# Batch rounds regrouped from twelve steps into six double steps, with the scores weighted in place

## What was changed

TensorE's round becomes six double steps. Each issues the scores of two units, the hop turns of both, whole-array work (turns, feed-forward products, router products), and then the value products of the same two units. The product with the decay is written over the decay, `scoresT` goes, and `decay` has four buffers. The value products of the pairs alternate between banks 4 and 5 and are turned within their bank. The lists of the other engines are written anew in the same double steps, and the statistics of the first two query tiles move into the round before.

```diff
+    DECAYS = 4
+    DOUBLES = UNITS // 2
...
-        decay = [place(HPT * 4 * P).rearrange("p (e c) -> p e c", e=HPT) for _ in range(3)]
-        scoresT = [place(HPT * 4 * P).rearrange("p (e c) -> p e c", e=HPT) for _ in range(2)]
+        decay = [place(HPT * 4 * P).rearrange("p (e c) -> p e c", e=HPT) for _ in range(DECAYS)]
...
+        def pair_bank(p):
+            return 4 + p % 2
...
 # ScalarE, unit_decay
-                    act.wait_ge(dve_a.sem, dve_a.done(r.b, ("mul", (u - 3) % UNITS), 1 if u < 3 else 0))
+                    act.wait_ge(pe_a.sem, pe_a.done(r.b, ("value", (u - DECAYS) % UNITS), 1 if u < DECAYS else 0))
...
 # VectorE, unit_weights
-                    dve.wait_ge(pe_a.sem, pe_a.done(ra.b, ("value", (u - 2) % UNITS), 1 if u < 2 else 0))
...
-                    nc.vector.tensor_tensor(scoresT[u % 2][:, :, 0:width], got[:, :, 0:width],
-                                            decay[u % 3][:, :, 0:width], ALU.mult).then_inc(
+                    d = decay[u % DECAYS][:, :, 0:width]
+                    nc.vector.tensor_tensor(d, got[:, :, 0:width], d, ALU.mult).then_inc(
                         dve_a.sem, dve_a.step(("mul", u)))
...
 # VectorE, the second and the fourth double step
+                if ra:
+                    two_weights(1)
+                if rp:
+                    value_means(0)
+                    stats_query(rp, 2)
+                    stats_query(rp, 3)
+                    value_means(1)
+                    norm_query(rp, 2)
+                    norm_query(rp, 3)
+                if rf:
+                    layer(rf, 0)
...
+                if rf:
+                    router(rf, 0)
+                if rp:
+                    gates_1()
+                if ra:
+                    two_weights(3)
+                    pair_sums(ra, 1)
+                if rf:
+                    layer(rf, 2)
+                    output(rf, 0)
+                if rp:
+                    gates_2()
...
 # TensorE
                 def turn_queries(t):
                     pe.wait_ge(dve_p.sem, dve_p.done(rp.b, ("norm", t)))
-                    pe.wait_ge(act_p.sem, act_p.done(rp.b, ("x", t - 1) if t else ("c", 1)))
...
+                    pe.wait_ge(act_p.sem, act_p.done(rp.b, (("c", 2), ("c", 3), ("x", 0), ("x", 2))[t]))
+                    turn(X_BANK[t], xq_norm[t % 2]).then_inc(pe_p.sem, pe_p.step(("x", t)))
...
+                for d in range(DOUBLES):
+                    if rp and d == 5:
+                        gate_stats()
                     if ra:
-                        scores(s)
...
+                        scores(2 * d)
+                        scores(2 * d + 1)
+                        hop_scores(2 * d)
+                        hop_scores(2 * d + 1)
+                    if d == 0:
+                        if rf:
+                            turn_back(rf, 3)
+                        if rp:
+                            turn_context(0)
+                        if rg:
+                            base(rg, 3)
+                        elif rp:
+                            turn_context(1)
+                    if rp and d == 1:
+                        turn_context(2)
+                        turn_context(3)
+                        turn_queries(0)
+                        turn_queries(1)
+                    if rp and d == 2:
+                        turn_queries(2)
+                    if ra and d in BACK:
+                        turn_back(ra, BACK[d])
+                    if d == 2:
+                        if rf:
+                            turn_ffn(rf, 0)
+                        if rp:
+                            turn_queries(3)
+                    if rf and d >= 3:
+                        base(rf, d - 3)
+                    if rf and d >= 2:
+                        routes(rf, d - 2)
+                    if ra:
+                        weigh(2 * d)
+                        weigh(2 * d + 1)
+                    if rp and d == 2:
+                        gates()
```

More of the change, by code:

```diff
@@ L346, in build @@
[L346 to L389, removed]
+        C_TURN, C_BANK = [0, 0, 1, 1], [4, 7, 6, 7]
+        X_TURN, X_BANK = [1, 1, 2, 2], [6, 7, 6, 6]
+        CENTER = [1, 1, 2, 3]
+        MIX_AT = 2 * P
+        BACK = {2: 0, 3: 1, 5: 2}
+        SCALE = [1, 2, 3, 4]
+        X1_B = [2, 3, 4, 5]
+        def at_step(table, d):
+            return [t for t in tiles if table[t] == d]
@@ new lines, in pair_bank @@
+        def pair_bank(p):
+            return 4 + p % 2
+        dve_p = Stage(sem("dve_p"), [(n, t) for t in (0, 1) for n in ("stats", "mean")] +
+                      [("norm", 0), ("norm", 1), ("vsum", 0), ("vmean", 0), ("stats", 2), ("mean", 2), ("stats", 3),
+                       ("mean", 3), ("vsum", 1), ("vmean", 1), ("norm", 2), ("norm", 3), ("vsum", 2), ("vmean", 2),
+                       ("vsum", 3), ("vmean", 3), "zi", "abs", "min", "logf", "cum", "a", "cmax", "maxlog"])
+        pe_p = Stage(sem("pe_p"), [("c", t) for t in tiles] + [("x", t) for t in tiles] + ["gates", "stats"])
@@ L391, in build @@
+        act_p = Stage(sem("act_p"), [(n, t) for t in (0, 1) for n in ("ln", "rstd")] + [("c", t) for t in tiles] +
+                      [("x", 0), ("x", 1)] + [(n, t) for t in (2, 3) for n in ("ln", "rstd")] +
+                      [("x", 2), ("x", 3), "gctx", "exp", "ln", "floor", "stats"])
+        pool_p = Stage(sem("pool_p"), [("center", t) for t in tiles])
         hop_loaded = [sem(f"hop_loaded{i}") for i in range(2)]
         pe_a_steps = []
[L393 to L396, removed]
@@ L413, in build @@
         NORM = ["minus", "ln", "rstd", "shift", "norm"]
[L414 to L437, removed]
@@ new lines, in build @@
+        LAYER = ["x1", "stats", "mean"]
+        dve_f_steps, act_f_steps, pe_f_steps = [[[], []] for _ in range(3)]
+        for d in range(1, DOUBLES + 1):
+            part = d // DOUBLES
+            if 3 <= d:
+                dve_f_steps[part] += [(n, d - 3) for n in ROUTER]
+            if d < 3:
+                dve_f_steps[part] += [(n, d - 1) for n in LAYER]
+            if d == 3:
+                dve_f_steps[part] += [(n, 2) for n in LAYER]
+            if 3 <= d:
+                dve_f_steps[part].append(("out", d - 3))
+            if d == 4:
+                dve_f_steps[part] += [(n, 3) for n in LAYER]
+            if 3 <= d:
+                act_f_steps[part].append(("exp", d - 3))
+            if 2 <= d < DOUBLES:
+                act_f_steps[part] += [(n, d - 2) for n in NORM]
+            if 3 <= d:
+                act_f_steps[part].append(("mixT", d - 3))
+            if 2 <= d < DOUBLES:
+                act_f_steps[part].append(("xT", d - 2))
+            if d == 2:
+                pe_f_steps[part].append(("turn", 0))
+            if 3 <= d:
+                pe_f_steps[part].append(("mix", d - 3))
+            if 3 <= d < DOUBLES:
+                pe_f_steps[part].append(("turn", d - 2))
+            if 3 <= d:
+                pe_f_steps[part].append(("base", d - 3))
+            if 2 <= d < DOUBLES:
+                pe_f_steps[part].append(("route", d - 2))
@@ L614, in run @@
                         load_hop(rp, 0, i)
[L615 to L642, removed]
@@ new lines, in run @@
+                if ra:
+                    load_hop(ra, 1, (0, 1))
+                    load_hop(ra, 1, (2, 3))
+                if rf:
+                    load_residual(rf, 1)
+                if ra:
+                    load_top(ra, 2)
+                if rg:
+                    store_out(rg, 3)
+                if ra:
+                    load_hop(ra, 2, (0, 1))
+                    load_hop(ra, 2, (2, 3))
+                    load_top(ra, 3)
+                    load_hop(ra, 3, (0, 1))
+                    load_hop(ra, 3, (2, 3))
@@ new lines, in run @@
+                if rf:
+                    load_residual(rf, 2)
+                    load_residual(rf, 3)
+                if rn:
+                    load_queries(rn)
+                    load_context(rn)
+                if rf:
+                    store_out(rf, 0)
+                if rp:
+                    if ra:
+                        load_hop(rp, 0, (0, 1))
+                        load_hop(rp, 0, (2, 3))
+                    sp.wait_ge(dve_p.sem, dve_p.done(rp.b, "cmax"))
+                    sp.dma_start(top_dram[rp.b, :, :], g_z[0:NH, :]).then_inc(top_stored, 16)
+                    load_top(rp, 0)
@@ L694, in mask_future @@
                     pool.wait_ge(act_a.sem, act_a.done(r.b, ("exp", u)))
-                    d = decay[u % 3]
+                    d = decay[u % DECAYS]
                     if u % 3 == 1:
@@ new lines, in center @@
+                def center(t):
+                    pool.wait_ge(dve_p.sem, dve_p.done(rp.b, ("vmean", t)))
+                    pool.wait_ge(pe_a.sem, pe_a.done(rp.b, ("value", UNITS - 1), 2))
+                    nc.gpsimd.tensor_tensor(values[rp.par][:, t, :, 0:VC],
```

(248 more changed lines are left out.)

331 lines of the change are left out of this document (92 added, 239 removed).

## What the kernel has to compute

```python
pos_emb = rpe[hops]                                   # hops is 512 x 512
log_D = log_fg_matrix + ig[:, :, None, :]             # causal, -inf above the diagonal
D = jnp.exp(log_D - max_log_D)
k_hop = jnp.einsum('bhvc,vmhc->bhvm', qh, pe)
qk = jnp.einsum('bhsd,bhtd->bhst', qh, k_scaled)
C = (qk + k_hop) * D
Cn = C / (normalizer + EPS)
h = Cn @ vh                                           # then a layer norm per head
...
logits = jnp.einsum('td,ed->te', xf, gate_w)          # top 2 of 10, of which 8 have experts
moe = jnp.einsum('ter,te,eor->to', z, ew, lora_B) * SCALING
out = jnp.einsum('td,od->to', xf, base_w) + base_b + moe
```

## The kernel as it stood

| | |
|---|---|
| median of 3 runs | 4,140.06 us |
| profiled execution, its own time | 4,142.75 us |
| span of the trace | 4,140.1 us |
| TensorE busy (share of span) | 3,396.8 us (82%) |
| VectorE busy | 2,543.8 us (61%) |
| ScalarE busy | 1,914.3 us (46%) |
| GpSimd busy | 2,038.2 us (49%) |
| mean granted TensorE clock | 0.896 |

### Its profile

One profiled execution on the slowest core, in us unless ns is written; L12 is line 12 of the kernel. 1 busy time (PEld: TensorE's weight loads), 2 busy tenths in 40 slices (PEclk: granted clock), 3 DMA queues, 4 the chain that ended last, 5 costly groups with the idle time before them and its releaser, 6 DMA issues.

```text
span 4140.1 us, 70527 instructions
## 1 busy us (share of the span) xinstructions
PE 3396.8 (82%) x24884; PEld 1957.5 (47%) x24884; DVE 2543.8 (61%) x5113; ACT 1914.3 (46%) x4609; POOL 2038.2 (49%) x2248
## 2 busy tenths in 40 slices
PE   4656556565766667666799999999999999999998
PEld 3434334333434444444455555555555555555554
DVE  4333334333434434434688888888888888888885
ACT  2323233232333333333556566666656666665664
POOL 4454554545555555555244444444444444444444
PEclk7777778777888888888899999999999999999999
DMA  7767776767888787887555555555555555555552
GB/s 217 220 214 230 225 238 215 235 215 226 255 257 256 243 261 252 255 258 239 181 160 160 170 158 174 163 157 168 162 167 157 171 167 158 167 165 168 152 152 76
DMA packets 409680, 814.15 MB, mean 197 GB/s; under 512 B 100314, under 2 KB 204762, under 8 KB 407284
## 3 DMA queue, kind: packets, MB, share of 16 engines
q1 hardware_dynamic: 303860, 453.05, 35.5%
q0 software_dynamic: 87040, 285.28, 22.6%
q10 hardware_dynamic: 18432, 71.31, 4.7%
HBM read 632.67 MB, written 176.69 MB: 195 GB/s over the span
## 4 chain that ended last, share of the span: by engine, by line
PE 76%; another core or an unknown queue 8%; DVE 7%; issue 4%; ACT 3%; DMA 2%; SPq 0%; POOL 0%; ACTq 0%; DVEq 0%
PE psum L1270 15%; PE psum L1410 11%; PE psum L1286 10%; PE psum L1353 8%; PE psum L1361 8%; PE psum L1377 8%; PE psum L1297 6%; PE psum L1428 3%; PE psum L1328 3%; PE psum L1412 3%; PE psum L1240 2%; DVE arena L522 2%; DVE arena L984 2%; DVE arena L510 1%
## 5 line engine op out<-in xcount | busy, mean ns | idle before, releaser
L683 POOL DMA_INDIRECT arena<-in_L_xattn_rpe_dram,arena x768 | 729.0, 949 | 594.4 <-PE psum L1270 292.4
L1270 PE MATMUL psum<-arena 128*128 128x128 f32 x4352 | 730.6, 318 | 285.2 <-ACT arena L513 100.0
L1270 PEld LDWEIGHTS psum<-arena 128*128 128x128 f32 x4352 | 565.7, 162 | 582.6 <-issue 421.8
L522 DVE COPY arena<-psum 128x416 f32<-128x416 f32 (+15 forms) x512 | 224.5, 441 | 854.2 <-remote 374.2
L1286 PE MATMUL psum<-arena 64*32 64x416 f32 (+7 forms) x8192 | 485.9, 469 | 269.0 <-issue 77.5
L522 ACT COPY arena<-psum 128x416 f32<-128x416 f32 (+15 forms) x512 | 199.4, 390 | 947.2 <-remote 426.4
L826 ACT ACTIVATE arena<-arena 128x512 f32<-128x512 f32 (+3 forms) x1024 | 503.7, 560 | 6.5 <-DMA arena<-gate_rows 5.7
L1410 PE MATMUL psum<-arena 128*128 128x512 f32 x1024 | 487.6, 603 | 0.0
L674 POOL DMA_INDIRECT arena<-in_L_xattn_rpe_dram,arena x320 | 302.6, 946 | 323.8 <-PE psum L1270 188.2
L1081 DVE TENSOR_TENSOR arena<-psum,arena 128x1024 f32<-128x1024 f32 (+1 forms) x384 | 397.8, 1042 | 88.3 <-PE psum L1361 82.4
L702 POOL TENSOR_SCALAR_AFFINE_SELECT arena<-arena 128x256 f32<-128x256 f32 x256 | 104.8, 409 | 682.4 <-ACT arena L826 579.4
(11 more groups left out here) (106 smaller groups left out, 4876.4 us busy)
## 6 DMA issues: line engine op xcount, KB each, us to landing
arena<-in_x_dram SPq DMA_DIRECT2D x256, 256.0 KB, 3.3
arena<-gate_rows SPq DMA_DIRECT2D x128, 512.0 KB, 4.3
arena<-in_x_dram SPq DMA_DIRECT2D x512, 64.0 KB
arena<-in_ctx_dram SPq DMA_DIRECT2D x32, 1024.0 KB, 7.6
out_dram<-arena SPq DMA_DIRECT2D x128, 256.0 KB, 2.3
arena<-in_L_xattn_rpe_dram,arena POOLq DMA_INDIRECT x1088
arena<-hop_products SPq DMA_DIRECT2D x128, 128.0 KB, 2.6
arena<-hop_products SPq DMA_DIRECT2D x128, 120.0 KB, 2.5
```

What stands on the lines that cost most here:

```text
L522: copy(hop_out[c][:, lo:lo + width], bank(3 + 2 * (v % 2) + i, width)).then_inc(*line.inc(o))
L683: nc.gpsimd.indirect_dma_start(out=rows[v][:, t, :], out_offset=None, in_=rpe[:, :], in_offset=bass.IndirectOffsetOnAxis(ap=here[:, t, v:v ...
L1270: last = nc.tensor.transpose(turn_bank(o)[:, q * P:(q + 1) * P], own[:, q * P:(q + 1) * P], ident)
```

## Expected

TensorE was taken to bound the batch rounds. From 4,140 us, fewer passages would save 120 to 135 us, less some 50 us of TensorE waiting: 4,055 us expected, range 3,985 to 4,120, with a 0.78 chance of faster by over 0.2%.

## Timing with the edit

Run time went up by 4.2%.

The changed kernel takes 4,312.01 us (median of 8 runs, 4,307.1 to 4,319.24) against 4,138.24 us of the kernel before (8 runs): a ratio of 1.0419, 95% interval 1.0408 to 1.0431. It is 174 us slower, where 85 us faster was forecast.

A forecast was written before the change was run, and what follows sets the result against it.

The forecast's parts named there:

- A passage between half-array and whole-array products costs 0.14 to 0.16 us, and 27 fewer give 3.8 to 4.3 us a round: TensorE's rounds: some 47 switches between product shapes a round become about 20, saving 120 to 135 us in all.
- TensorE will wait about 1.5 us a round: Allowance of some 50 us in all for TensorE waiting in the second double step, with four copy-bound turns against long VectorE lists.
- The likeliest way to a slower kernel is that value products wait for their weightings: Every double step: VectorE's ordered lists delay value products by over 0.8 us, giving 4,170 us; chance of slower 0.16.
- 90% was forecast: VectorE's 55 us of busy time a round would make it 90% busy in a round of 61.5 us.
- One buffer less and weighting in place change nothing: VectorE's products of scores and decay: neither edit removes VectorE time; a product takes 1,042 ns in the mean.

## Review

### Why the prediction was wrong

The kernel became 4.2% slower where about 2% faster was forecast. The main cause is new standing time of TensorE, 6.7 us in each round of 71.2, with 2.3 us more from products that ran at a lowered clock behind it; fewer changes between half-array and whole-array products gave only 3.6 us of that back. Shown by runs: with two pieces of VectorE's and ScalarE's lists put into another order, and TensorE's own list untouched, the kernel fell from 1.0419 to 1.0034 of the time before; with gate operations on three engines moved as well it reached 0.9930.

- *A passage between half-array and whole-array products costs 0.14 to 0.16 us, and 27 fewer give 3.8 to 4.3 us a round.* Right in kind and a little high in sum. The round's products took 65.8 us before and 62.2 after at full clock, 3.6 us less. With the hop turns put between the scores again, on top of the faster orders, each of twelve passages a round cost 0.18 us in the trace and the kernel took 33 us longer. 27 passages at 0.18 us would be 4.9 us; why the regrouping gave less isn't shown.

- *TensorE will wait about 1.5 us a round.* This is the step that failed: it waited 6.7 us. The allowance was set from VectorE's busy share and from four turns that wait for bank copies in the second double step. These copies cost 0.35 us. What cost 4.6 us was the third double step, which wasn't followed through: a tile of the feed-forward layer is normalised, turned, copied and sent to the router there, while before the turn and the router product had each a step of their own, 65.8 / 12 = 5.5 us apart. Its statistics stood last in VectorE's list of the double step before, and ScalarE issued 2.91 us of decays ahead of the copies that TensorE needed. With the statistics early and nothing else changed, the wait for the normalisation fell from 1.9 to 0.4 us but the kernel only from 1.0419 to 1.0312 of the time before (4,280.2 us beside 4,152.4); with the decays and a pair's output put behind the copies and nothing else changed, the wait of 2.7 us went and the kernel fell to 1.0130 (4,208.6 us).

- *The likeliest way to a slower kernel is that value products wait for their weightings.* The engine named was half of the cause, and the mechanism was wrong: VectorE's order held up TensorE, but ScalarE's did so more, and the value products didn't wait for their weightings. The third wait, 1.5 us, was for the router's mix (the low-rank products weighted for the chosen experts), behind gate operations and a scan in VectorE's list. It grew to 2.6 us when the two larger waits went, and fell to 0.9 us a round when the gate operations were moved, with VectorE 85% busy where 90% was forecast. So this too was the order of a list; that VectorE had no room isn't shown.

- *No term for the clock.* The sum took every product at full clock. Behind two waits of 1.9 and 2.7 us with one turn between them the granted clock was 0.68 over the next 9.6 us, which cost 2.3 us a round; with the decays moved the wait of 1.9 us stood alone and was followed by 8.7 us at 0.80. With both waits gone the mean over the rounds was 0.99, and 1.00 with the gates moved as well.

- *One buffer less and weighting in place change nothing.* Nothing speaks against it: a weighting took 1,040 ns after and 1,042 before. ScalarE now waits 1.3 us a round for a decay buffer to come free, but VectorE's weightings wait for scores alone, and none of TensorE's waits is for a weighting.

What stays open: the kernel with all of these moves still waits about 2.4 us a round, chiefly for the router's mix and the normalisation, and an order that avoids these too wasn't tried. The alternating banks, the weighting in place and the earlier query statistics weren't taken back one by one, so what each of them gives or costs isn't shown.

### What to carry to other kernels

When steps of a software pipeline are merged, a saving in the bounding engine's list is the easy part to read; the slack of every chain that crosses engines has to be counted anew, list by list. Follow the longest chain through one merged step (here VectorE's statistics, ScalarE's normalisation, a turn, a copy, a product) and see what each in-order list holds ahead of its link: 2.9 us of work with no hurry in front of a 0.6 us copy was worth 2.9% of the kernel's time (1.0419 to 1.0130 of the time before, the clock that came back included). And price a wait of the matrix engine at more than its length, since the clock can fall behind it: here behind two waits of 1.9 and 2.7 us, and behind one of 1.9 us that stood alone.

### What the runs showed of the hardware that was not expected

The granted clock was 0.68 over 9.6 us behind 4.6 us of waiting broken by one short turn: 2.3 us were lost behind those 4.6, half of their length again. Single waits did it too: 0.80 over 8.7 us behind one of 1.9 us (only ScalarE's list reordered), 0.78 over 7.7 us behind one of 2.8 us (both lists reordered). Behind a single wait of 1.5 us it stayed at 1.00 (the changed kernel).

Small operations of VectorE show very different lengths. The same 128x8 operation of the router, in the kernel with the gates moved:

```profile
3022.44 0.29 DVE L1233 TENSOR_SCALAR arena<-arena 128x8 f32<-128x8 f32 x1 [1.17 <-ACT arena L861]
...
3060.30 1.19 DVE L1233 TENSOR_SCALAR arena<-arena 128x8 f32<-128x8 f32 x1
```

And GpSimd at the time of the long one:

```profile
3060.20 1.26 POOL L701 TENSOR_TENSOR arena<-arena 128x512 f32<-128x512 f32 x1
```

The long one ends at 3,061.49, just as GpSimd's addition of two tiles does (3,061.46). Over 2,200 to 2,900 us of that kernel the operation stands 43 times: the 22 that start while GpSimd adds two tiles take 1.19 to 1.21 us, the other 21 take 0.29 us. The Trainium skill ("SBUF — State Buffer", SBUF: two separate sides) says that the two engines share a port pair that, for some of VectorE's operations, one engine holds for a whole instruction while the other is blocked; that would fit, but the long ones always stand at the same two places of a round, and no run here took GpSimd's operation away, so the cause is argued only. If it holds, part of VectorE's busy time, on which the forecast of a 90% share rested, is waiting.
